# Entry into the iterated stage of a convolution network: who lays out the last image, who fills the first h, and when

## The diff under test

- Of the last image, GpSimd no longer lifts x by EPS and lays it out. VectorE does both in one operation for each of the 8 blocks, right after its last sum. `xp` is allocated last in `mix`.
- The block of `mix` no longer ends with a wait for the stores of `xb_d`; SyncE waits for them in `nnmf`, behind the loads of the first four images.
- The tile `start` lives outside both stages and is set in `prep`.
- In `nnmf`, VectorE sets two narrower zero areas of `nu` and those of h ahead of its twelve weight copies. ScalarE fills the lower half of the first image's h, VectorE that of the second, GpSimd the upper halves of both. The third and fourth image are filled by VectorE (lower) and GpSimd (upper), in slot 1 of turns 0 and 1, each in one operation.

```diff
@@ -282,6 +284,12 @@
                 for name, value in (("minus1", -1.0), ("half", 0.5), ("eps", EPS), ("ln_eps", LN_EPS),
                                     ("sum_eps", C * EPS), ("neg_eps", -EPS)):
                     link(V.memset(const(Wt, name, 128), value))
+                link(V.memset(Wt["start"][:], 1.0 / C))
+                link(V.memset(Wt["start"][:, 2 * IA:ROW], 0.0))
+                for at, value in ((IA, 0.0), (2 * IA, 1.0 / C)):
+                    for r in range(AR):
+                        q = a_block(r, 0) * GC
+                        link(V.memset(Wt["start"][q:q + GC, at:at + 1], value))
                 link(V.memset(Wt["onesw"][:], 1.0))
                 link(V.memset(Wt["meanw"][:], 1.0 / C))
                 dve.wait_ge(sel, 1)
...
@@ -377,18 +385,18 @@
         xc = sb("xc", [C, HW])
         hid = sb("hid", [128, KH, HW])
         xr, rs, sq = hid[0:C, 0, :], hid[0:C, 1, :], hid[0:C, 2, :]
-        xp = sb("xp", [C, NPOS, JB, IA])
         yb = sb("yb", [C, 4, N])
         rr = sb("rr", [C, 4, N])
         zz = sb("zz", [C, 2, N])
         kvm = sb("kvm", [C, 2, C])
+        xp = sb("xp", [C, NPOS, JB, IA])
         aps = [ctx.enter_context(nc.psum_tensor(f"aps{i}", [128, 512], F32)) for i in range(4)]
         vps = [ctx.enter_context(nc.psum_tensor(f"vps{i}", [128, 512], F32)) for i in range(4)]
 
 
         full = {name: sem(name + "_full") for name in
                 ("h1", "x1", "kv", "q", "kk", "den", "num", "prj", "ctr", "var", "w1", "w2", "ctr2", "var2", "sum")}
-        xres_loaded, x3_stored, xb_stored = sem("xres_loaded"), sem("x3_stored"), sem("xb_stored")
+        xres_loaded, x3_stored = sem("xres_loaded"), sem("x3_stored")
         h1_zeroed, h1_ready, dw_step, x1_ready = sem("h1_zeroed"), sem("h1_ready"), sem("dw_step"), sem("x1_ready")
         kv_ready, k_squared, kp_ready, kvm_ready = sem("kv_ready"), sem("k_squared"), sem("kp_ready"), sem("kvm_ready")
         q_squared, qp_ready = sem("q_squared"), sem("qp_ready")
...
@@ -458,7 +466,6 @@
                 turns(sp, body)
                 sp.wait_ge(ma_loaded, 16 * len(list(taps())))
                 sp.wait_ge(x3_stored, 16 * B)
-                sp.wait_ge(xb_stored, 16 * B)
 
             @block.tensor
             def _(pe):
...
@@ -718,8 +725,10 @@
 
                 pool.wait_ge(xp_zeroed, 1)
                 turn(0)
-                with pool.Fori(1, B) as b:
+                with pool.Fori(1, B - 1) as b:
                     turn(b)
+                norm(B - 1, 0)
+                norm(B - 1, 1)
 
             @block.vector
             def _(dve):
...
@@ -821,6 +830,15 @@
                                sum_t, n).then_inc(sum_z, 1)
                         if front and c == 3:
                             products(b + 1, front)
+                    if not front:
+                        dve.wait_ge(sum_z, NCH * b + NCH)
+                        dve.wait_ge(xb_stored, 16 * b)
+                        x4 = xr.rearrange("p (j r i q) -> p r q j i", r=BR, i=IA, q=BC)
+                        r4 = rs.rearrange("p (j r i q) -> p r q j i", r=BR, i=IA, q=BC)
+                        for n, (r, q) in enumerate(B_POS):
+                            dst = xp[:, n, 1 - r:1 - r + H // BR, :]
+                            V.scalar_tensor_tensor(out=dst, in0=x4[:, 1 - r, q], scalar=EPS, in1=r4[:, 1 - r, q],
+                                                   op0=ALU.add, op1=ALU.mult).then_inc(xp_ready, 1)
 
                 V.memset(h1[:, 0:H + 2:H + 1, :], 0.0).then_inc(h1_zeroed, 1)
                 V.memset(h1[:, 1:1 + H, 0:W + 2:W + 1], 0.0).then_inc(h1_zeroed, 1)
...
@@ -889,14 +907,14 @@
     mb = sb("mb", [128, G, 2, 128])
     x, h, nu, gs, ys = M["x"], M["h"], M["nu"], M["gs"], M["ys"]
     pr, pu, pz = M["pr"], M["pu"], M["pz"]
-    start = sb("start", [128, ROW])
+    start = Wt["start"]
     y = sb("y", [128, 2, 2, NB])
     hs, hs_last = sb("hs", [128, G, NA]), M["hs_last"]
 
     turned, mb_ready = sem("turned"), sem("mb_ready")
     x_loaded = [sem(f"x_loaded{b}") for b in range(IMG)]
     hs_stored = sem("hs_stored")
-    zeros_set, start_set, h_upper, h_lower = sem("zeros_set"), sem("start_set"), sem("h_upper"), sem("h_lower")
+    zeros_set, h_upper, h_lower, h_first = sem("zeros_set"), sem("h_upper"), sem("h_lower"), sem("h_first")
     doubled = [[sem(f"doubled{b}_{k}") for k in range(PAIRS)] for b in range(IMG)]
     recon_full, recon_logged, y_ready, t_ready, nu0_ready, nu_ready = (
         sem("recon_full"), sem("recon_logged"), sem("y_ready"), sem("t_ready"), sem("nu0_ready"), sem("nu_ready"))
...
@@ -918,7 +936,18 @@
         item = windows(h[half, b, g, :])[:, :, rows_in, :]
         n = g.stop - g.start
         value = start[half].rearrange("p (g j w) -> p g j w", g=1, j=1).broadcast_to([64, n, JB - 1, ROW])
+        if engine is nc.scalar:
+            return engine.activation(item, value, ACT.Copy)
         return engine.tensor_copy(item, value)
+
+    def filled(engine, m, b, k):
+
+        if isinstance(m, int) and m == 0:
+            engine.wait_ge(h_first, 1)
+            engine.wait_ge(zeros_set, 5)
+        else:
+            engine.wait_ge(h_lower, refills(m, b, k) - 1)
+        engine.wait_ge(h_upper, refills(m, b, k))
 
     def pair(k):
         return slice(2 * k, 2 * k + 2)
...
@@ -979,7 +1008,7 @@
         def double(m, b, k):
             if final(m):
                 if m + IMG < TURNS:
-                    sp.wait_ge(h_lower, refills(m + IMG, b, k))
+                    sp.wait_ge(h_lower, refills(m + IMG, b, k) - 1)
                     sp.sem_inc(doubled[b][k], 32)
                 return
             sp.wait_ge(norm_ready, m * PAIRS + k + 1)
...
@@ -1001,6 +1030,7 @@
 
         for b in range(IMG):
             load(b, b)
+        sp.wait_ge(xb_stored, 16 * B)
         slots(sp, step)
         store(TURNS - 2, IMG - 2)
         store(TURNS - 1, IMG - 1)
...
@@ -1032,8 +1062,7 @@
             u = m * PAIRS + k
             wait(pe, nu_ready, u - 1)
             if isinstance(m, int) and m % HALF < IMG:
-                pe.wait_ge(h_lower, refills(m, b, k))
-                pe.wait_ge(h_upper, refills(m, b, k))
+                filled(pe, m, b, k)
             else:
                 pe.wait_ge(doubled[b][k], 8 * (m - b))
 
...
@@ -1112,6 +1141,7 @@
             if k == 1:
                 turn(total, m, b, -1)
 
+        fill_h(nc.scalar, 0, slice(0, G), False).then_inc(h_first, 1)
         for k in range(PAIRS):
             recon(0, 0, k)
             if k > 0:
...
@@ -1168,11 +1198,14 @@
             if k == PAIRS - 1:
                 total(m, b, False)
             turn(renew, m, b, -2, k)
-
-        pool.wait_ge(start_set, 10)
-        for b in range(IMG):
+            if isinstance(m, int) and m < IMG - 2 and k == 1:
+                pool.wait_ge(nu0_ready, (m + 1) * PAIRS + k + 1)
+                fill_h(P, m + 2, slice(0, G), True).then_inc(h_upper, 1)
+                pool.wait_ge(h_upper, m + 3)
+
+        for b in range(2):
             fill_h(P, b, slice(0, G), True).then_inc(h_upper, 1)
-        pool.wait_ge(h_upper, IMG)
+        pool.wait_ge(h_upper, 2)
         for k in range(PAIRS):
             recon(0, 0, k)
         slots(pool, step)
...
@@ -1228,34 +1261,23 @@
                 return
             V.tensor_tensor(own, own, windows(r), ALU.mult).then_inc(norm_ready, 1)
 
+        V.memset(nu[0:64, :, :, :, IA:IA + 1], 0.0).then_inc(zeros_set, 1)
+        V.memset(nu[64:128, :, :, :, 2 * IA:ROW], 0.0).then_inc(zeros_set, 1)
+        V.memset(h[0:64, :, :, 0:ROW], 0.0).then_inc(zeros_set, 1)
+        V.memset(h[0:64, :, :, JB * ROW:HN], 0.0).then_inc(zeros_set, 1)
+        V.memset(h[64:128, :, :, (JB - 1) * ROW:HN], 0.0).then_inc(zeros_set, 1)
         for i in range(2 * G):
             dve.wait_ge(turned, i + 1)
             V.tensor_copy(mb[:, i // 2, i % 2, :], pr[i // 2 % 2][:, i % 2, 0:128]).then_inc(mb_ready, 1)
 
-        def edge(at, value, first):
-            for r in range(AR):
-                q = a_block(r, 0) * GC
-                if first:
-                    dve.wait_ge(start_set, first)
-                V.memset(start[q:q + GC, at:at + 1], value).then_inc(start_set, 1)
-
-        V.memset(nu[:, :, :, :, IA:ROW], 0.0).then_inc(zeros_set, 1)
-        V.memset(start[:], 1.0 / C).then_inc(start_set, 1)
-        edge(IA, 0.0, 1)
-        V.memset(start[:, 2 * IA:ROW], 0.0).then_inc(start_set, 1)
-        edge(2 * IA, 1.0 / C, 6)
-        V.memset(h[0:64, :, :, 0:ROW], 0.0).then_inc(zeros_set, 1)
-        V.memset(h[0:64, :, :, JB * ROW:HN], 0.0).then_inc(zeros_set, 1)
-        V.memset(h[64:128, :, :, (JB - 1) * ROW:HN], 0.0).then_inc(zeros_set, 1)
-        dve.wait_ge(zeros_set, 4)
-        dve.wait_ge(start_set, 10)
-        for b in range(IMG):
-            fill_h(V, b, slice(0, G), False).then_inc(h_lower, 1)
+        fill_h(V, 1, slice(0, G), False).then_inc(h_lower, 1)
 
         def step(m, b, k):
             update(m, b, k)
```

(12 more changed lines are left out.)

## The computation

```python
def nnmf_conv(x, w):                       # 6 groups, 3x3, 25 iterations
    wp = jnp.abs(w)
    wp = wp / jnp.maximum(wp.sum(axis=(1, 2, 3), keepdims=True), EPS)
    wt = transpose_kernel(wp, HEADS)
    x = x / jnp.maximum(x.sum(axis=1, keepdims=True), EPS)
    h = jnp.full((...), 1.0 / cout, x.dtype)
    def step(h, _):
        recon = conv2d(h, wt, HEADS)
        nu = x / jnp.maximum(recon, EPS)
        h = h * conv2d(nu, wp, HEADS)
        h = h / jnp.maximum(h.sum(axis=1, keepdims=True), EPS)
        return (h, None)
    h, _ = lax.scan(step, h, None, length=ITERS)
    return h
x = x + nnmf_conv(jnp.maximum(layernorm_cf(x, g1, b1), EPS), Wc)
# then a layer norm and an MLP per position, with a residual
```

## Where the time went without the edit

| | before |
|---|---|
| time, median of 3 | 5032.37 us (5031.97 to 5037.93) |
| profiled execution, its own time | 5027.69 us |
| its span | 5025.9 us |
| mean granted TensorE clock | 0.974 |
| busy: TensorE, VectorE, ScalarE, GpSimd | 95%, 70%, 80%, 53% |
| quotients L1129 on GpSimd | 600 of 1927 ns |

### Its profile

How to read it: one execution, slowest core, us unless ns; L and a number is a source line. 1 busy time by engine, 2 the same in 40 slices (tenths; PEclk the granted TensorE clock), 3 DMA queues, 4 the chain that set the end, 5 groups by cost and what they waited for, 6 DMA issues and landing times.

```text
span 5025.9 us, 71669 instructions
## 1 busy us (share of the span) xinstructions
PE 4756.7 (95%) x23730; PEld 2275.8 (45%) x23730; DVE 3509.2 (70%) x4720; ACT 4000.8 (80%) x5028; POOL 2677.6 (53%) x1847
## 2 busy tenths in 40 slices
PE   4999999959999999999999899999999999998899
PEld 2444444414544444554444344444444444443344
DVE  5777777557777777777777677777777777776554
ACT  2677766648888888888888788888888888886665
POOL 0444444356656666566656665666656655564332
PEclk8999999969999999999999999999999999999999
DMA  2111110034455454555455645545455545545332
GB/s 42 36 60 40 39 39 29 20 60 62 73 75 75 73 75 73 75 75 74 73 75 75 95 72 75 75 73 75 73 75 74 74 73 75 75 73 89 93 78 58
DMA packets 2194309, 338.62 MB, mean 67 GB/s; under 512 B 2176288, under 2 KB 2188864, under 8 KB 2188864
## 3 DMA queue, kind: packets, MB, share of 16 engines
q1 hardware_dynamic: 2192448, 318.47, 39.6%
q10 hardware_dynamic: 1792, 19.27, 1.4%
HBM read 49.74 MB, written 39.22 MB: 18 GB/s over the span
## 4 chain that ended last, share of the span: by engine, by line
PE 72%; POOL 2%; DVE 2%; issue 1%; DMA 1%; ACT 1%; SPq 0%; POOLq 0%; DVEq 0%
PE pu L1027 16%; PE pu L1022 16%; PE pr L1022 16%; PE pr L1027 16%; PE pz L1061 3%; PE pr L1374 2%; PE pz L1380 1%; PE pu L1380 1%; DVE field L1476 1%; POOL field L921 1%; PE pr L1385 1%; POOL quotients L1129 1%; DMA field<-field 0%; DMA field<-ha_scratch 0%; SPq L976 0%
## 5 line engine op out<-in xcount | busy, mean ns | idle before, releaser
L1129 POOL TENSOR_TENSOR quotients<-field,y 128x812 f32<-128x812 f32 x600 | 1156.4, 1927 | 1313.2 <-ACT y L1086 1312.4
L1022 PE MATMUL pu<-quotients,mb 128*64 128x406 f32 x4800 | 966.6, 515 | 26.3 <-DVE field L1202 26.3
L1022 PE MATMUL pr<-field,ma 128*64 128x406 f32 x4800 | 947.3, 508 | 38.8 <-DVE quotients L1195 19.3
L1202 DVE TENSOR_TENSOR field<-field,pu 128x406 f32<-128x406 f32 x1200 | 638.6, 574 | 481.3 <-PE pu L1027 470.9
L1027 PE MATMUL pu<-quotients,mb 128*64 128x406 f32 x4800 | 965.6, 515 | 0.0
L1027 PE MATMUL pr<-field,ma 128*64 128x406 f32 x4800 | 944.1, 506 | 0.0
L1195 DVE SCALAR_TENSOR_TENSOR quotients<-pr,quotients 128x812 f32<-128x812 f32 x600 | 602.6, 1004 | 463.7 <-POOL quotients L1129 455.9
L1082 ACT ACTIVATE y<-pr,cst 128x812 f32<-128x812 f32 x600 | 559.0, 932 | 319.8 <-PE pr L1027 319.7
L1022 PEld LDWEIGHTS pu<-quotients,mb 128*64 128x64 f32 x4800 | 402.4, 135 | 464.1 <-issue 426.0
L1022 PEld LDWEIGHTS pr<-field,ma 128*64 128x64 f32 x4800 | 392.8, 135 | 483.1 <-issue 409.6
L1190 DVE SCALAR_TENSOR_TENSOR pr<-pr,y 128x812 f32<-128x812 f32 x600 | 602.7, 1004 | 6.9 <-ACT y L1086 6.9
(11 more groups left out here) (177 smaller groups left out, 5139.2 us busy)
## 6 DMA issues: line engine op xcount, KB each, us to landing
field<-field SPq DMA_DIRECT2D x1152, 210.2 KB, 4.9
xb_scratch<-xp SPq DMA_DIRECT2D x8, 1218.0 KB, 8.1
field<-xb_scratch SPq DMA_DIRECT2D x64, 152.2 KB, 7.5
field<-ha_scratch SPq DMA_DIRECT2D x8, 1218.0 KB, 12.3
xin<-in_x ACTq DMA_DIRECT2D x8, 1176.0 KB, 7.4
x<-in_x SPq DMA_DIRECT2D x8, 1176.0 KB, 8.6
x_scratch<-x SPq DMA_DIRECT2D x8, 1176.0 KB, 5.6
field<-x_scratch SPq DMA_DIRECT2D x8, 1176.0 KB, 8.6
```

What stands on the lines that cost most here:

```text
L1022: nc.tensor.matmul(banks[half, i], middle(i)[:, half], moving(i, 0), start=True, stop=True, skip_group_check=True)
L1129: P.tensor_tensor(nu[:, (b * PAIRS + k) % NUB, :, :, 0:IA], x[:, b, pair(k)].rearrange("p g (j i) -> p g j i", i=IA), y[:, (b * PAIRS + k) ...
L1202: V.tensor_tensor(item, item, pu[:, i, 0:NA].rearrange("p (j w) -> p j w", w=ROW), ALU.mult).then_inc(update_used, 1)
```

## A guess before measuring

The prediction took the passage between the stages, where nothing overlaps, to be wholly on the path: 5032.4 - 19 (earlier loop begin) - 20 (entry) + 9 (fills in the slots), near 5002 us, range 4994 to 5011.

## Measured

New time over old: 0.9937, so faster.

The changed kernel takes 5001.27 us (median of 4 runs, 4995.8 to 5007.69) against 5032.65 us before: a ratio of 0.9937, 95% interval 0.9921 to 0.9953. That is 31.4 us less. The profiled execution of the changed kernel has a span of 4994.0 us, that of before 5025.9: 31.9 us less.

The account below looks back on a forecast made before the run.

Parts of the forecast that it names:

- the loop's earlier begin: Between the stages: VectorE lays out the last image, its store is not awaited; loop begins near 1047.2 instead of 1066.3, 19 us earlier.
- the entry: From the loop's begin to the first quotients: 17.5 us instead of 37.8 with fewer fills ahead, saving some 20 us.
- two fills in the slots: Third and fourth h, filled by both engines inside the loop: TensorE's next convolution waits, 4 to 5 us each, 9 lost.
- VectorE's eight layouts: End of the first stage: layouts of the last image on VectorE, about 5 us from its row of 0.62 us.
- the wait for the store: End of the first stage: store issued at about 1046.8 and no longer awaited, so the loop begins near 1047.2.
- The steps: After the loop's begin: fill and weight copies over 6.5 us, first convolution 11, ScalarE's three steps 14, product and quotient 17.5.
- its slack: In the slots: VectorE has about 1.9 us to spare ahead of an update, against fills of 4 to 6.8 us.
- The forecast's way to a slower kernel: In the loop: fills stall TensorE, its clock halves for several turns, costing over 45 us, for 5045 us; slower 0.02.

## Afterwards

### Why the prediction was right, and in which terms it was off

The forecast was 5002 us, from 19 us for the loop's earlier begin, 20 us for the entry, less 9 us for two fills in the slots. 5001.27 us were measured. The main cause of the gain is idle time of TensorE at the passage between the stages: from the last sum of the first stage to the first quotients of the loop the trace shows 62.4 us before and 24.1 us after, of which TensorE was busy 10.3 and 9.4 us. With the first stage's end put back to what it was (layout on GpSimd, store awaited), the kernel took 5018.58 us, 17.3 us more; the other 14 us are the entry, net of what the slots cost.

- **The loop begins 19 us earlier.** It was 17.5 us, counted from the last sum. VectorE's eight layouts were put at 5 us, by a row of 0.62 us for a contiguous 96x448 tile, and took 6.23: 0.78 us each, though they have only 392 elements in a row. They read both inputs at a step of four elements and both from SBUF, where the row of 0.62 us reads one from PSUM; no run tells which of the two it is. From the store's issue to the loop's begin 0.4 us was assumed and 0.83 measured. That the wait for the store stood on the path was right: with it alone put back, the loop began 5.4 us later from the last sum, and none of it came back by the first quotients.
- **The entry saves 20 us.** It was 20.75. The steps were put at 6.5, 11, 14 and 17.5 us after the begin, and came at 6.95, 10.6, 13.4 and 17.0. One wait wasn't in the forecast: GpSimd's first product waited for the load of x, which landed at 13.9 us, 0.4 us behind ScalarE. It cost almost nothing, since the two ended together. The forecast gave the whole saving to the fills, and that was incomplete: GpSimd's fills also used to begin late. In the kernel before they began 7.9 us after the loop's begin, once VectorE had set the tile `start`:

```profile
1074.27 24.40 POOL L921 COPY field<-start 64x4872 f32<-64x4872 f32 x4 [14.20 <-DVE start L1240]
```

With `start` set ahead of both stages they begin at once. With all four fills of GpSimd and three of VectorE put back into the entry, and the rest as changed, GpSimd's four took 21.93 us and the first quotients came at 27.4 us, against 37.7 before: of these 10.4 us, 7.9 are the earlier begin and 2.5 the shorter row of fills. Moving the third and fourth fills out gave the other 10.4. No run puts `start` alone back, so its share is read from the traces. ScalarE's fill matters too: with VectorE doing that fill the first quotients came at 22.0 us, 5 us later, of which 1.2 us are a first convolution at a granted clock of 0.5.

- **The fills in the slots cost 9 us.** The net was 7.95 in the changed kernel's trace, and 9.5 to 12.1 in three other traces with the same two fills, where the granted clock stayed lower for longer; but the reason given was incomplete. The forecast took 4 to 6.8 us as the time VectorE needs for a fill, less its slack. In truth VectorE needs 2.7 us: it waits for GpSimd's fill. In the slot its fill ends 2.56 us after GpSimd's (1085.71 + 4.29 = 1090.00, VectorE 1092.56); with GpSimd's fill moved away it took 2.68 us, and TensorE's wait fell from 4.07 to 1.23 us. That also is why four fills on each side took 6.8 us apiece before: 4.3 and 2.5, in turns. The Trainium skill, in "SBUF — State Buffer", section "Who interferes with whom", says that a copy of VectorE in a two-port mode and an operation of GpSimd share a port pair, and that the later one stands still until the other has ended, rather than both running slower. This case's traces agree, with 2.68 us alone and 5.51 us behind GpSimd. It goes the other way too: GpSimd's product behind VectorE's fill in the slot took 4.26 us instead of 1.92, and ended 1.79 us after that fill.
- **TensorE's clock.** The forecast's way to a slower kernel was a clock that falls behind the fills for several turns. The granted clock did fall to 0.5, but for one convolution each: eight matmuls in 2.13 to 2.90 us instead of 1.54, together 3.1 us beyond the waits of 6.94. That makes 10.0 us gross. Some 2.2 us were saved on the other side, since the first convolution after the first quotients ran at a granted clock of 1.0, with 1.59 us for eight matmuls where it had taken 2.98 before; 7.8 remain, beside the 7.95 measured. The forecast had neither of the two. That saving is luck of this execution: in four other traces of kernels with a fill in the slots the same convolution took 4.3 to 5.5 us, against 5.0 before and 2.8 here.
- **What moved the time and wasn't forecast.** The first stage was 2.4 us longer in this execution, and the iterations from the third total on 2.9 us shorter. The kernels with single pieces put back gave 1048 to 1053 us and 3473.5 to 3477.5 us there, a scatter wider than either. In all of them, and in the changed kernel, the first stage's last image took 104.3 to 104.7 us, against 99.6 in the one trace of the kernel before, with a lower granted clock over eight matmuls; whether the change brings that about is open. That the sum hits within 1 us is therefore partly luck.

The placing of the third and fourth fill isn't where the gain is: with both put back into the entry the kernel took 5002.61 us, 1.3 us more; the first quotients came 10.4 us later, and the slots ran 7.9 us shorter.

### What to carry to other kernels

Read the seam between two stages as a chain of its own: what the last engine does, what the block waits for at its end, what the first useful operation of the next stage needs. An engine that is idle there is free help: ScalarE filled one half in 4.31 us beside a fill of GpSimd, and GpSimd's took 4.3 us as without it. What the setup needs, like the tile `start`, is better made ahead of the passage. But a piece of setup that is merely moved into a busy loop cost here nearly what it cost ahead of it: 7.9 us against 10.4. Two fills of this kind that are given to VectorE and GpSimd at the same moment run one after the other; give the second to ScalarE, or to another moment.

### What was unexpected of the hardware

- A VectorE copy that waits for GpSimd is shown as busy for its whole length: 5.51 us for 2.7 us of work. Only the end time, 2.5 us after GpSimd's end, gives it away. And the waiting copy went first: with three fills of GpSimd in a row, VectorE's got in between the second and the third, and the three took 15.23 us, against 8.53 for two (the third ended 4.16 us after VectorE's fill, about the length of one fill of GpSimd; the order is worked out from these ends).
- The length of a pause didn't tell TensorE's clock behind it: after 3.77 us of idling a convolution started at a granted clock of 1.0 (1.59 us for eight matmuls), in another execution after 3.41 us at 0.5 (2.97 us); after 1.23 us it was 1.0 (1.59 us), after 2.87 us 0.5 (2.90 us).
